# An expert layer whose second half runs one chunk later, with the weight split in two phases

## The chip, the cores and the metric

The kernel runs on one core of a Trainium2 chip. The metric is device time in microseconds (us) of one execution; the time of a kernel is the median of its runs. The core has a matrix engine (TensorE, PE in the rows), three engines for elementwise work (VectorE or DVE, ScalarE or ACT, GpSimd or POOL), and SyncE (SP), which here only issues transfers.

## What is computed

1250 rows of 1024 numbers pass a graph convolution and then a layer with eight experts. Every row is sent to two of the eight experts, and each expert has two matrices with a gelu between them:

```python
logits = flat @ router_w.T + router_b
topk_vals, topk_idx = jax.lax.top_k(logits, TOP_K)
topk_w = jax.nn.softmax(topk_vals, axis=-1)
out = jnp.zeros_like(flat)
for e in range(n_exp):
    cw = jnp.sum(jnp.where(topk_idx == e, topk_w, 0.0), axis=-1)
    y = jax.nn.gelu(flat @ w1[e].T + b1[e], approximate=False)
    y = y @ w2[e].T + b2[e]
    out = out + y * cw[:, None]
out = out.reshape(b, s, h) + hidden_states
return _layernorm(out, ln_w, ln_b)
```

The change concerns only this loop over the experts. The 2500 pairs of row and expert make 312 rows per expert on average.

## The kernel before

Graph convolution and routing take the first 400 us. The expert stage then works in chunks of 384 rows (three tiles of 128). With the inputs here each expert has exactly one chunk, so that there are eight, numbered 0 to 7 as their experts. For each chunk:

- GpSimd gathers the rows (`gather`, L497, three indirect transfers) and their routing weights (`gather_weights`, L491). There is one buffer for the rows, so the gather of chunk c+1 waits until chunk c has been turned (`x4_done`).
- TensorE turns the rows (`turn4`, L1547): eight slices, six matmuls each, in two PSUM banks. ScalarE copies the high half of a slice (`turned`, L754), VectorE the low half (L1199).
- `up` (L1551) is the first layer: 96 matmuls in three f16 products, as wide as the expert needs. The code stands four times, for the widths 296, 312, 336 and 384, each copy behind an `If` (L1599).
- ScalarE takes the gelu (L780), and VectorE splits the result into a high and a low half (L1236, L1237).
- `down` (L1571) is the second layer, six groups k = 0 to 5 of twelve matmuls. In it stand the turns of the next chunk: two slices ahead of the groups and one behind each. VectorE adds the bias and multiplies by the routing weight (L1248, L1252), and GpSimd adds the three tiles into DRAM (L544).

Weights arrive as eight pieces per expert of 512 KB each in four staging slots (SP, L633). ScalarE makes the high half (`piece_hi`, L760), VectorE the low half (`piece_lo`, L1210), and that frees the slot. Pieces 0 to 3 are the first matrix, 4 to 7 the second. During chunk c all eight pieces of expert c+1 are made: four at its start, four in its `down`.

On TensorE the code of an expert (`expert`, L1605) reads its plan word, waits for the weights and runs `chunk` in a `Fori(c0, c1)`, here once. The code of experts 1, 6 and 7 stands by itself; that of 2 and 3 is the body of a loop that runs twice, and so serves 4 and 5 too. Ahead of expert 1 stands an `If(more)` round a loop with one `chunk` for more chunks of expert 0, and ahead of the last chunk an `If(c_last > c0)` round a loop with a whole `chunk`. Neither is entered with these inputs.

Of the kernel before, what the change touches and what calls it, by code (L numbers as in the profile page):

```python
# [13 lines left out]
ds = bass.ds  # L14
# [12 lines left out]
NE = 8  # L27
# [30 lines left out]
EARLY = 4  # L58
# [24 lines left out]
def build(nc, x, src, dst, dst_rows, wst, b, router_w, router_b, b1, b2, ln_w, ln_b,  # L83
          x2_rows, cw_rows, acc_rows, slot_table, out):
    ctx = ExitStack()
    with ctx:
# [125 lines left out]
        ids_first = sb("ids_first", [P, len(FIRST)], I32)  # L212
        cw_next = sb("cw_next", [P, CT * NE], F32)
        cw_chunk = sb("cw_chunk", [P, CT * NE], F32)
# [9 lines left out]
        assert at + FK * CH // 2 <= NT * NP * 3 // 4  # L224
        y_out = [work[:, i * D:(i + 1) * D] for i in range(CT)]
# [49 lines left out]
        cw_in = sem("cw_in")  # L275
        cw_stored = sem("cw_stored")
# [110 lines left out]
        def _(pool):  # L387
# [126 lines left out]
            c_last = pool.value_load(last_chunk[:], min_val=NE - 1, max_val=MAXC - 3)  # L514

            def chunk(c, first, last=False):
                st4.enter(2 * c)
                if not last:
                    for i in range(CT):
                        pool.wait_ge(gathered[i], 16 * c + 16)  # L520
                    pool.wait_ge(cw_in, 16 * CT * (c + 1))
                    settle(pool)
                    chunk_ids(c + 1, ids)
                    if not first:
                        pool.wait_ge(x4_done, DK * c + DK)
                        settle(pool)
                    gather(gx)
                    pool.wait_ge(cw_copied, c + 1)
                    settle(pool)
                    gather_weights()  # L530
                if first:
                    add_lnb(NT - 2)
                    add_lnb(NT - 1)
                else:
                    for i in range(CT):
                        pool.wait_ge(added[i], 16 * c)
                    pool.sem_inc(rows_added, 1)
                if last:
                    pool.sem_inc(last_adds, 1)
                chunk_ids(c, ids_out)  # L540
                for i in range(CT):
                    pool.wait_ge(y_ready, CT * c + (i + 1))
                    settle(pool)
# [3 lines left out]
                    if last:  # L547
                        pool.wait_ge(added[i], 16 * c + 16)
                        pool.sem_inc(last_adds, 1)

            chunk(0, True)
            with pool.Fori(1, c_last) as c:
                chunk(c, False)
# [1150 lines left out]
```

## Time and profile before

| | us |
|---|---|
| median of 3 runs | 799.15 |
| lowest and highest | 798.77 and 800.33 |
| profiled execution, first to last instruction | 794.9 |
| TensorE busy | 606.8 |
| VectorE busy | 557.5 |
| ScalarE busy | 234.0 |
| GpSimd busy | 268.2 |

The span of the profiled execution is 4.25 us below the median; the rest of a run lies around the span. The three fields to read in a row of the order of time are the start, the length of the group, and in brackets how long the engine was idle before it and who released it.

### The profile page before, as it was taken

To read this page: it belongs to the slowest core of one execution; us is meant where nothing else is said; L and a number is where in the kernel's file an instruction comes from. 1 tells how busy PE (TensorE), PEld (TensorE's weight loads), DVE (VectorE), ACT (ScalarE), POOL (GpSimd) and SP (SyncE) were. 2 spreads that over 40 slices of the span, in tenths; PEclk is the share of its full clock that TensorE was granted. 3 is DMA by queue.
4 is the path that set the end of the run, shared out by engine and by line. 5 is a ranking of instruction groups with operands and counts; after the bars stand their busy time and mean duration, and the time that the engine had idled before them with its cause. 6 is when DMAs were issued, how large, how long until landed. Compare 5 with 4: busy or idle time off the path is not lost.

```text
span 794.9 us, 12609 instructions
## 1 busy us (share of the span) xinstructions
PE 606.8 (76%) x3974; PEld 331.4 (42%) x3975; DVE 557.5 (70%) x1281; ACT 234.0 (29%) x317; POOL 268.2 (34%) x205
## 2 busy tenths in 40 slices
PE   0578999999999999995769499797799649778000
PEld 0234554444454454442554256363456325344000
DVE  6888999999986599999856357475557362705560
ACT  5411111111114123343523234242334231301550
POOL 5622222210120137867453415151515150301081
PEclk9999999999999999998688799898899789979555
DMA  6870000000001723343473909394939299413895
GB/s 219 313 279 1 1 0 0 0 0 0 0 1 55 291 88 127 134 159 127 144 240 86 314 12 277 125 273 145 277 116 279 105 277 383 63 23 74 235 183 116
DMA packets 36039, 110.12 MB, mean 139 GB/s; under 512 B 9057, under 2 KB 9470, under 8 KB 35966
## 3 DMA queue, kind: packets, MB, share of 16 engines
q1 hardware_dynamic: 25054, 74.38, 25.8%
q0 software_dynamic: 9760, 30.52, 17.4%
q10 hardware_dynamic: 1152, 4.19, 1.5%
q8 instruction: 52, 0.85, 0.4%
q14 instruction: 21, 0.17, 0.1%
HBM read 72.27 MB, written 36.81 MB: 137 GB/s over the span
## 4 chain that ended last, share of the span: by engine, by line
PE 50%; DVE 20%; DMA 10%; issue 9%; POOL 4%; ACT 2%; DVEq 1%; POOLq 1%; SPq 0%; ACTq 0%
PE ps L1380 11%; DMA counts<-x_rows,ids 5%; PE ps L1585 5%; PE ps L1586 5%; PE ps L1587 5%; PE ps L1415 4%; PE ps L1417 3%; PE ps L1416 3%; PE ps L1565 3%; PE ps L1566 3%; PE ps L1567 3%; POOL out_dram L562 2%; PE ps L1547 2%; DMA acc_rows<-work,ids_out 2%; DVE last_ends L1123 2%
## 5 line engine op out<-in xcount | busy, mean ns | idle before, releaser
L958 DVE TENSOR_SCALAR wbuf<-early,src_f 128x1250 f16<-128x1250 f16 (+1 forms) x172 | 112.3, 653 | 7.4 <-issue 6.9
L544 POOL DMA_INDIRECT acc_rows<-work,ids_out x24 | 47.5, 1981 | 206.3 <-DVE work L1252 192.9
L1380 PE MATMUL ps<-wbuf 128*128 128x512 f16 x516 | 103.5, 356 | 16.0 <-DVE wbuf L959 15.8
L429 POOL TENSOR_TENSOR work<-work 128x1024 f16<-128x1024 f32 x19 | 40.4, 2127 | 216.8 <-ACT work L669 150.8
L1565 PE MATMUL ps<-counts,wbuf 128*128 128x296 f16 (+4 forms) x256 | 76.6, 305 | 39.4 <-issue 33.0
L1210 DVE SCALAR_TENSOR_TENSOR wbuf<-stage,wbuf 128x1024 f16<-128x1024 f32 x56 | 67.0, 1218 | 21.2 <-ACT wbuf L760 21.2
L1380 PEld LDWEIGHTS ps<-wbuf 128*128 128x128 f16 x516 | 47.5, 101 | 71.8 <-DVE wbuf L959 34.7
L1566 PE MATMUL ps<-counts,wbuf 128*128 128x296 f16 (+4 forms) x256 | 76.5, 304 | 0.4 <-issue 0.4
L1474 PE MATMUL ps<-wbuf,counts 128*128 128x512 f16 x200 | 75.8, 379 | 0.5 <-DVE wbuf L1036 0.5
L1567 PE MATMUL ps<-counts,wbuf 128*128 128x296 f16 (+4 forms) x256 | 76.2, 303 | 0.0
L1585 PE MATMUL ps<-wbuf,counts 128*128 128x512 f16 x192 | 76.1, 396 | 0.0
L1475 PE MATMUL ps<-wbuf,counts 128*128 128x512 f16 x200 | 75.8, 379 | 0.0
L1586 PE MATMUL ps<-wbuf,counts 128*128 128x512 f16 x192 | 75.8, 395 | 0.0
L1587 PE MATMUL ps<-wbuf,counts 128*128 128x512 f16 x192 | 75.5, 393 | 0.0
L760 ACT ACTIVATE wbuf<-stage 128x1024 f16<-128x1024 f32 x56 | 57.6, 1048 | 24.9 <-DMA stage<-wst_in 14.1
L754 ACT ACTIVATE counts<-ps 128x384 f16<-128x384 f32 (+1 forms) x64 | 29.2, 463 | 119.1 <-PE ps L1547 112.2
L1415 PE MATMUL ps<-wbuf 128*128 128x512 f16 x160 | 60.7, 379 | 1.3 <-DVE wbuf L983 1.3
L1417 PE MATMUL ps<-wbuf 128*128 128x512 f16 x160 | 60.7, 379 | 0.0
L1416 PE MATMUL ps<-wbuf 128*128 128x512 f16 x160 | 60.7, 379 | 0.0
L1236 DVE CAST counts<-counts 128x384 f16<-128x384 f32 x32 | 11.8, 370 | 67.1 <-ACT counts L780 67.1
L1248 DVE SCALAR_TENSOR_TENSOR work<-ps,wbuf 128x512 f32<-128x512 f32 x48 | 33.2, 691 | 35.1 <-PE ps L1587 32.8
L959 DVE TENSOR_SCALAR wbuf<-early,dst_f 128x128 f16 (+1 forms) x172 | 56.0, 325 | 0.0
(266 smaller groups left out, 1109.7 us busy)
## 6 DMA issues: line engine op xcount, KB each, us to landing
stage<-wst_in SPq DMA_DIRECT2D x72, 512.0 KB, 6.9
t<-x_in SPq DMA_DIRECT2D x2, 4096.0 KB, 15.0
acc_rows<-work SPq DMA_DIRECT2D x10, 512.0 KB, 3.3
x_rows<-work SPq DMA_DIRECT2D x10, 512.0 KB, 2.7
out_dram<-t SPq DMA_DIRECT2D x10, 512.0 KB, 12.5
wbuf<-b_in ACTq DMA_DIRECT2D x8, 512.0 KB, 8.2
wbuf<-acc_rows SPq DMA_DIRECT2D x8, 512.0 KB, 7.2
x_rows<-early SPq DMA_DIRECT2D x3, 512.0 KB, 5.6
```

The costliest lines, as they stand in the source:

```text
L958: v.tensor_scalar(onehots[:, u * OHW:u * OHW + w], iota16[:, 0:w], src_f[:, ds(k, 1)], None, ALU.is_equal)
L1380: ins = mm(count_ps[:, lo:lo + w], onehots[:, u * OHW + NP:(u + 1) * OHW], onehots[:, u * OHW + lo:u * OHW + lo + w], start=start, stop=Fa ...
L1415: mm(o, x_hi, w_hi[:, ws], start=(k == 0), stop=False)
L1416: mm(o, x_hi, w_lo[:, ws], start=False, stop=False)
L1417: ins = mm(o, x_lo, w_hi[:, ws], start=False, stop=(k == DK - 1))
L1474: mm(o, ct_hi[:, cs], hs[:, at:at + HALF], start=(m == 0), stop=False, skip_group_check=True)
L1565: mm(o, w_hi[:, ws], x_hi, start=(j == 0), stop=False)
L1566: mm(o, w_hi[:, ws], x_lo, start=False, stop=False)
L1567: ins = mm(o, w_lo[:, ws], x_hi, start=False, stop=(j == DK - 1))
L1585: mm(down_ps[n], y_hi[:, ys], w_hi[:, ws], start=(f == 0), stop=False)
L1586: mm(down_ps[n], y_hi[:, ys], w_lo[:, ws], start=False, stop=False)
L1587: ins = mm(down_ps[n], y_lo[:, ys], w_hi[:, ws], start=False, stop=(f == FK - 1))
```

## The change

`down` of chunk c-1 now runs behind `up` of chunk c, in one `step(c)`. It turns chunk c+1, so that all turns are finished after group 2 of 6 and not after group 5. Chunk 1 is turned by itself ahead of the first step. GpSimd asks for the rows of the following chunk behind the first of its three adds, in the middle of `down`, and no longer behind the third. VectorE drains `down` of chunk c-1 and then splits the gelu of chunk c. A second copy of the routing weights (`cw_turned`) holds them until they are needed.

Pieces 0 to 3 of the next expert are split in groups 2 to 5 of the `down` in a step, and pieces 4 to 7 at the beginning of the expert's own step. On TensorE the first chunk of an expert is a straight `step` with the four widths; further chunks are behind an `If(c1 > c0 + 1)` round a loop with a whole `step` of fixed width. For the last expert, where the last chunk may be its first, an `If(c_last > c0)` with such a loop stands between the last two `down`.

The parts for GpSimd and TensorE, and the core of that for ScalarE and VectorE:

```diff
+            def step(c, first=False, more=True):
+
+                if not first:
+                    for i in range(CT):
+                        pool.wait_ge(added[i], 16 * c - 16)
+                    pool.sem_inc(rows_added, 1)
+                chunk_ids(c - 1, ids_out)
+                scatter(c - 1, 0)
+                if more:
+                    next_rows(c + 2)
+                for i in range(1, CT):
+                    scatter(c - 1, i)
+                if more:
+                    next_weights(c + 2)
+
...
+            next_rows(1)
+            next_weights(1)
+            add_lnb(NT - 2)
+            add_lnb(NT - 1)
+            next_rows(2)
+            next_weights(2)
+            step(1, True)
+            with pool.Fori(2, c_last - 1) as c:
                 st4.enter(2 * c)
...
+                step(c)
+            st4.enter(2 * c_last - 2)
+            step(c_last - 1, more=False)
+            st4.enter(2 * c_last - 1)
+            step(c_last, more=False)
+            st4.enter(2 * c_last)
+            for i in range(CT):
+                pool.wait_ge(added[i], 16 * c_last)
+            pool.sem_inc(rows_added, 1)
+            pool.sem_inc(last_adds, 1)
+            chunk_ids(c_last, ids_out)
+            for i in range(CT):
+                scatter(c_last, i)
+                pool.wait_ge(added[i], 16 * c_last + 16)
+                pool.sem_inc(last_adds, 1)
...
+            def step(c, e, h, own=False, following=False, turn=True):
+
+                if own:
+                    for j in range(HALFP, PIECES):
+                        piece_hi(e - 1, j, e_hi[h])
+                gelus(c, e)
+                if turn:
+                    for j in range(DK):
+                        turned(c + 1, j)
+                        if following and 2 <= j < 2 + HALFP:
+                            piece_hi(e, j - 2, e_hi[1 - h])
+
...
-                            piece_lo(e, EARLY + k - 1, split)
-                if last:
-                    return
-                dve.wait_ge(y_ready, c * CT + CT)
+                        if turn and k < 3:
+                            turned(c + 2, 2 * k + 2)
+                            turned(c + 2, 2 * k + 3)
+                        if pieces is not None and k >= 2:
+                            piece_lo(pieces[0], k - 2, pieces[1])
+
...
+            def step(c, e, h, turn=True, pieces=None):
+
+                down_out(c - 1, e, h, turn, pieces)
+                y_split(c, y_hi, y_lo)
+                shift_weights(c)
+
+            def expert(e, h, before_in, own_in):
                 plan = dve.value_load(plans[0:1, ds(e, 1)], min_val=0, max_val=PLAN ** 2 * 4 - 1)
-                c0, c1 = plan // (4 * PLAN), plan // 4 % PLAN
-                dve.wait_ge(b2_in[h], pair * 16 + 16)
+                c0, c1 = plan // (4 * PLAN) + 1, plan // 4 % PLAN
+                own = e_hi[h], e_lo[h]
+                for j in range(HALFP, PIECES):
+                    piece_lo(e - 1, j, own)
+                dve.wait_ge(b2_in[1 - h], before_in)
                 if isinstance(e, int) and e == NE - 1:
...
                 else:
-                    chunk(c0, e, h, split)
+                    step(c0, e - 1, 1 - h, pieces=(e, (e_hi[1 - h], e_lo[1 - h])))
...
-            def down(c, w_hi, w_lo, last=False):
-
-                if not last:
-                    turn4(c + 1, 0)
-                    turn4(c + 1, 1)
+            def down(c, w_hi, w_lo, y_hi=y_hi, y_lo=y_lo, turn=True):
+
+                if turn:
+                    turn4(c + 2, 0)
+                    turn4(c + 2, 1)
...
@@ -1586,10 +1655,12 @@
                             mm(down_ps[n], y_hi[:, ys], w_lo[:, ws], start=False, stop=False)
                             ins = mm(down_ps[n], y_lo[:, ys], w_hi[:, ws], start=False, stop=(f == FK - 1))
                         ins.then_inc(down_done, 1)
-                        if not last:
-                            turn4(c + 1, k + 2)
-
-            def chunk(c, e, h, width=None, last=False):
+                        if turn and k < 3:
+                            turn4(c + 2, 2 * k + 2)
+                            turn4(c + 2, 2 * k + 3)
+
+            def step(c, h, hd, width=None, turn=True):
+
                 pe.wait_ge(gelu_done, c * FK + FK)
...
-                if not isinstance(e, int) or e:
-                    pe.wait_ge(e_lo_done, e * PIECES)
-                down(c, e_hi[h], e_lo[h], last)
+                down(c - 1, e_hi[hd], e_lo[hd], turn=turn)
 
             def expert(e, h):
                 plan = pe.value_load(plans[0:1, ds(e, 1)], min_val=0, max_val=PLAN ** 2 * 4 - 1)
-                c0, c1, width = plan // (4 * PLAN), plan // 4 % PLAN, plan % 4
-                pe.wait_ge(e_lo_done, e * PIECES - FK)
+                c0, c1, width = plan // (4 * PLAN) + 1, plan // 4 % PLAN, plan % 4
+                pe.wait_ge(e_lo_done, e * PIECES - HALFP)
                 settle(pe)
                 if isinstance(e, int) and e == NE - 1:
                     c_last = pe.value_load(last_chunk[:], min_val=NE - 1, max_val=MAXC - 3)
+                    step(c0, h, 1 - h, width, turn=False)
+                    pe.wait_ge(e_lo_done, e * PIECES)
                     with pe.If(c_last > c0):
-                        with pe.Fori(c0, c_last) as c:
-                            chunk(c, e, h, width)
-                    chunk(c_last, e, h, width, True)
+                        with pe.Fori(c0 + 1, c_last + 1) as c:
+                            for j in range(DK):
+                                turn4(c, j)
+                            pe.wait_ge(gelu_done, c * FK + FK)
+                            up(c, e_hi[h], e_lo[h])
+                            down(c - 1, e_hi[h], e_lo[h], y_last_hi, y_last_lo, turn=False)
+                    down(c_last, e_hi[h], e_lo[h], y_last_hi, y_last_lo, turn=False)
                 else:
-                    with pe.Fori(c0, c1) as c:
-                        chunk(c, e, h, width)
+                    step(c0, h, 1 - h, width)
+                    with pe.If(c1 > c0 + 1):
+                        pe.wait_ge(e_lo_done, e * PIECES)
+                        settle(pe)
+                        with pe.Fori(c0 + 1, c1) as c:
+                            step(c, h, h)
...
@@ -1635,14 +1714,15 @@
             for j in range(2):
                 turn_first(j, range(len(FIRST), CT)).then_inc(x4_done, 1)
             up(0, e_hi[0], e_lo[0], first=FIRST_CH)
-            down(0, e_hi[0], e_lo[0])
+            for j in range(DK):
+                turn4(1, j)
             pe.wait_ge(ranges2_done, 1)
             pe.wait_ge(plans_done, 1)
             more = pe.value_load(ranges2[0:1, 3, 0:1], min_val=0, max_val=1)
             end = pe.value_load(ranges2[0:1, 1, 0:1], min_val=1, max_val=MAXC - 2)
             with pe.If(more):
                 with pe.Fori(1, end) as c:
-                    chunk(c, 0, 0)
+                    step(c, 0, 0)
             expert(1, 1)
```

Three places in the built program show what moves. On TensorE, the end of the `down` of expert 6 and the beginning of expert 7, before (L1547 is the last turn, `last_chunk` the number of the last chunk):

```order
L1547 MATMUL ps<-ident,counts 128x128 x5
L1617 ISA
L1617 COMPARE_AND_BRANCH
L1606 TENSOR_LOAD plans
L1606 ISA x2
L1611 TENSOR_LOAD last_chunk [waits e_lo_done]
L1611 ISA x2
L1612 REGISTER_ALU
L1612 COMPARE_AND_BRANCH
```

The same place now. The branch of L1693 stands directly behind the last group of `down` and leads over a loop with 216 matmuls (96 of `up`, 72 of `down`, 48 of turns), of which the first is seen here:

```order
L1655 MATMUL ps<-wbuf,counts 128x512
L1656 MATMUL ps<-wbuf,counts 128x512
L1693 ISA
L1693 COMPARE_AND_BRANCH
L1696 UNCONDITIONAL_BRANCH [waits e_lo_done]
L1696 ISA
L1626 ISA [waits gelu_done]
L1634 MATMUL ps<-counts,wbuf 128x384 [waits x4_lo_done]
```

Such a branch now follows every `down` of experts 1 to 6, where before the program ran on from one expert's code into the next. Its target is the line of L1675 that reads the next plan:

```order
L1696 REGISTER_ALU
L1696 COMPARE_AND_BRANCH
L1693 UNCONDITIONAL_BRANCH
L1675 TENSOR_LOAD plans
L1675 ISA x2
L1680 TENSOR_LOAD last_chunk [waits e_lo_done]
L1680 ISA x2
L1664 ISA
L1670 REGISTER_ALU [waits gelu_done]
L1670 COMPARE_AND_BRANCH
```

On GpSimd, the body of the loop over the chunks, before (L497 gathers rows, L491 routing weights, L544 adds a tile of results):

```order
L497 DMA counts<-x_rows,ids 128x1024 [waits x4_done]
L497 DMA counts<-x_rows,ids 128x1024 x2
L491 DMA cw_next<-cw_rows,ids 128x8 [waits cw_copied]
L491 DMA cw_next<-cw_rows,ids 128x8 x2
L502 ISA [waits added2,added0,added1]
```

And now, where the gather (L502) has moved between the first and the second of the adds (L541):

```order
L541 DMA acc_rows<-work,ids_out 1664x1024 [waits y_ready]
L524 ISA
L525 REGISTER_ALU [waits gathered2,gathered1,gathered0]
L507 ISA [waits cw_in]
L507 TENSOR_LOAD chunk_at
L507 ISA x2
L508 ISA
L508 COPY ids<-slot_ids 128x3
L76 REGISTER_ALU
L529 REGISTER_ALU [waits pool_step4]
L502 DMA counts<-x_rows,ids 128x1024 [waits x4_done]
L502 DMA counts<-x_rows,ids 128x1024 x2
```

The gather is now issued when one tile of results is out; the adds of the second and third tile stand behind it.

## Rows read from the trace of the kernel before

**Rows 1.** The page: busy time of the engines, and the chain by engine.

```profile
PE 606.8 (76%) x3974; PEld 331.4 (42%) x3975; DVE 557.5 (70%) x1281; ACT 234.0 (29%) x317; POOL 268.2 (34%) x205
...
PE 50%; DVE 20%; DMA 10%; issue 9%; POOL 4%; ACT 2%; DVEq 1%; POOLq 1%; SPq 0%; ACTq 0%
```

**Rows 2.** Busy time by windows: start:end, length, engines, TensorE clock, DMA share, GB/s.

```profile
268.00:363.00 95.00, 89.26 (x695) 46.51 (x694) 85.83 (x248) 30.49 (x37) 57.87 (x33) 1.00 0.40 151
437.40:449.20 11.80, 0.51 (x7) 0.32 (x5) 7.57 (x17) 4.50 (x5) 7.47 (x7) 0.75 0.99 283
483.50:523.20 39.70, 33.30 (x219) 19.95 (x216) 23.78 (x39) 13.92 (x20) 13.68 (x11) 0.91 0.67 202
```

**Rows 3.** TensorE in order of time: first matmul of `up`, chunks 1, 2, 4, 6, 7.

```profile
449.22 0.44 PE L1565 MATMUL ps<-counts,wbuf 128*128 128x312 f16 x1 [11.31 <-issue]
...
483.91 0.29 PE L1565 MATMUL ps<-counts,wbuf 128*128 128x296 f16 x1
...
567.95 0.42 PE L1565 MATMUL ps<-counts,wbuf 128*128 128x296 f16 x1 [5.61 <-DVE wbuf L1210]
...
654.96 0.50 PE L1565 MATMUL ps<-counts,wbuf 128*128 128x384 f16 x1 [11.58 <-issue]
...
700.67 0.46 PE L1565 MATMUL ps<-counts,wbuf 128*128 128x336 f16 x1 [10.11 <-issue]
```

**Rows 4.** The same view: turns between `up` and `down`, chunks 2, 3, 4, 5.

```profile
500.28 0.56 PE L1547 MATMUL ps<-ident,counts 128*128 128x128 f16 x4 [4.13 <-issue]
503.11 1.04 PE L1547 MATMUL ps<-ident,counts 128*128 128x128 f16 x8 [2.27 <-DMA counts<-x_rows,ids]
...
537.73 0.29 PE L1547 MATMUL ps<-ident,counts 128*128 128x128 f16 x2 [1.31 <-DMA counts<-x_rows,ids]
...
542.83 1.04 PE L1547 MATMUL ps<-ident,counts 128*128 128x128 f16 x8 [2.14 <-DMA counts<-x_rows,ids]
...
584.32 0.28 PE L1547 MATMUL ps<-ident,counts 128*128 128x128 f16 x2 [1.70 <-issue]
...
619.51 0.60 PE L1547 MATMUL ps<-ident,counts 128*128 128x128 f16 x4 [4.72 <-issue]
```

**Rows 5.** Instruction queue: whole run, then windows 268:363, 438:449.5, 562:568, 690:701.

```profile
q8 instruction: 52, 0.85, 0.4%
...
q8 instruction: 7, 0.11, 0.5%
...
q8 instruction: 2, 0.03, 1.0%
...
q8 instruction: 1, 0.02, 1.0%
...
q8 instruction: 3, 0.05, 1.7%
```

**Rows 6.** GpSimd in order of time: last add of chunk 1, gather of chunk 3.

```profile
485.77 1.54 POOL L544 DMA_INDIRECT acc_rows<-work,ids_out  x1 [3.58 <-DVE work L1252]
...
488.45 1.37 POOL L497 DMA_INDIRECT counts<-x_rows,ids  x1 [0.93 <-POOL ids L503]
...
492.35 0.94 POOL L497 DMA_INDIRECT counts<-x_rows,ids  x1 [0.30 <-issue]
```

**Rows 7.** VectorE in order of time, end of the `down` of chunk 1.

```profile
482.44 1.22 DVE L1210 SCALAR_TENSOR_TENSOR wbuf<-stage,wbuf 128x1024 f16<-128x1024 f32 x1
483.77 0.69 DVE L1248 SCALAR_TENSOR_TENSOR work<-ps,wbuf 128x512 f32<-128x512 f32 x1
484.50 0.49 DVE L1252 TENSOR_SCALAR work<-work,cw_chunk 128x512 f32<-128x512 f32 x1
484.91 0.55 DVE L1199 TENSOR_TENSOR counts<-ps,counts 128x384 f16<-128x384 f32 x1
```

**Rows 8.** TensorE by line and form: `up` of chunk 2, then of chunk 4.

```profile
L1565 PE MATMUL ps<-counts,wbuf 128*128 128x296 f16 x32 | 9.3, 289 | 0.0
...
L1565 PE MATMUL ps<-counts,wbuf 128*128 128x296 f16 x32 | 10.4, 325 | 5.6 <-DVE wbuf L1210 5.6
```

More of the change, by code:

```diff
@@ L224, in build @@
         assert at + FK * CH // 2 <= NT * NP * 3 // 4
+        half = FK * CH // 2
+        y_last_hi, y_last_lo = [early[:, i * half:(i + 1) * half].bitcast(F16) for i in range(2)]
         y_out = [work[:, i * D:(i + 1) * D] for i in range(CT)]
@@ L513, in _ @@
             pool.wait_ge(chunks_done, 1)
-            c_last = pool.value_load(last_chunk[:], min_val=NE - 1, max_val=MAXC - 3)
-            def chunk(c, first, last=False):
-                st4.enter(2 * c)
-                if not last:
[L519 to L537, printed above, removed]
-                if last:
[L539 to L543, printed above, removed]
-                    g.indirect_dma_start(out=acc_rows, out_offset=bass.IndirectOffsetOnAxis(
-                        ap=ids_out[:, i:i + 1].bitcast(U32), axis=0), in_=y_out[i], in_offset=None,
-                        compute_op=ALU.add).then_inc(added[i], 16)
-                    if last:
-                        pool.wait_ge(added[i], 16 * c + 16)
-                        pool.sem_inc(last_adds, 1)
@@ L771, in _, with gelus @@
                 turned(0, j, FIRST_CH)
-            def chunk(c, e, split, first=False, last=False):
-                if split is not None and not first:
-                    for j in range(EARLY):
-                        piece_hi(e, j, split)
+            def gelus(c, e):
                 for f in range(FK):
                     act.wait_ge(up_done, c * FK + (f + 1))
+                    if not isinstance(c, int) or c:
+                        act.wait_ge(y_lo_done, c * FK + (f + 1 - FK))
                     settle(act)
@@ L1226, in _, with y_split @@
             v.tensor_copy(plans[:], plans_f[:]).then_inc(plans_done, 1)
-            def chunk(c, e, h, split, first=False, last=False):
-                st4.enter(c * LINKS4)
-                if split is not None and not first:
-                    for j in range(EARLY):
-                        piece_lo(e, j, split)
+            def y_split(c, hi, lo):
+                st4.enter(c * FK)
                 for f in range(FK):
@@ L1637, in _ @@
             up(0, e_hi[0], e_lo[0], first=FIRST_CH)
-            down(0, e_hi[0], e_lo[0])
+            for j in range(DK):
+                turn4(1, j)
             pe.wait_ge(ranges2_done, 1)
```

162 lines of the change are left out of this document (99 added, 63 removed).

## The prediction

> **What bounds the kernel now.** I read the page first, for the engine that the chain of waits rests on: TensorE has half of the chain and is busy for 76% of the span [rows 1]. Then the windows by stage. In one chunk of the expert stage (chunk 2, 39.7 us) TensorE is busy for 33.3 us, VectorE for 23.8 and GpSimd for 13.7 [rows 2], so no other engine is near its limit, and what a change can win here is TensorE's idle time. Third, TensorE in order of time, for where it is idle. There are two kinds of place.
>
> Behind `up`, ahead of `down`: chunk 2 waits 4.13 and then 2.27 us, chunk 3 waits 1.31 us, again 2.28 (a row not shown) and 2.14, chunk 4 1.70, chunk 5 4.72 [rows 4]. Rows that name the gather are what this change is about. The rest reads "issue": nothing in the profile released the engine.
>
> Ahead of `up`: chunk 2 starts without a wait, and so do 3 and 5. But chunk 1 waits 11.31 us, chunk 4 5.61, chunk 6 11.58, chunk 7 10.11 [rows 3], 38.6 us together. Three of them are "issue" as well. The fourth names a split of weights, which can't be it: TensorE wants 28 split pieces there, and 32 had been counted at the end of chunk 3. What these four have in common is in the program: each stands where TensorE branches over or back across much code (over the unused chunk loop ahead of expert 1; back to the head of the pair loop for expert 4; over three of the four width copies for expert 6; over the last loop and two copies for expert 7). Experts 2 and 5 run straight on. Fourth view, the transfers of short windows. The instruction queue moved 52 packets of 16 KB in the run. In a straight stretch of 95 us it moved 7 for 695 matmuls [rows 2, 5], one per some 100 to 120 matmuls, since a few were branched over. In the wait of chunk 1 it moved 2 packets, in that of chunk 4 one, in that of chunk 7 three, of which the last is the next block already [rows 5]. So I read these waits as instruction blocks fetched one after the other, **5.5 us for each** (38.6 over 7 blocks: 2, 1, 2, 2). The mean DMA share was 0.99 in the first [rows 2], with gathers and weights in the same engines.
>
> By the Trainium skill ("Runtime: NRT & Kernel Launch", Instruction fetch mechanics) code comes in blocks of 16 KiB, prefetch is purely sequential, and "a taken branch whose target isn't in the current 2-page window" must first fetch its target. Its block size and the waits at far branches agree with the trace. By the same section crossing a block is "mostly hidden", which holds for chunk 2 and not for these four; were it true of the new branches too, the sum would be that of rival A below.
>
> **The change part by part.** *The new branch.* Every `down` of experts 1 to 6, and the first of the last two, now ends in a branch over 216 matmuls, about 1.8 to 2 blocks. Two of these places had a far branch already in some form (ahead of expert 1; ahead of chunk 7, where the skipped loop has only moved). New are the waits ahead of chunks 2, 3, 4, 5, 6 and ahead of the last `down`: 6 blocks. A second cost stands behind it. A block fetched on demand has no successor in store, so a branch that was free before no longer is: the jump over the first width copy for chunk 3 (none to be seen now), and the first such jump for chunks 6 and 7. That is 3 more. Chunks 2, 4 and 5 use the first copy, whose end is in the next block; there I take 0.5 for all together. Sum 9.5 x 5.5 = **+52 us**. Bounds: 6 blocks at 4 us (the wait of chunk 2 behind `up`, the quietest single one [rows 4]) give 24, 12 at 5.8 (chunk 6 [rows 3]) give 70.
>
> *Overlap.* TensorE's queue runs some matmuls ahead, and the fetch of the block behind the current one may be under way when the branch comes: **-5**, from 0 to -12.
>
> *The gather.* Before, it was issued 4.7 us behind the last matmul of `down`, after the third add (485.77, then 488.45), and the last of the three at 492.35, to be used at 503.11 [rows 4, 6]. Now the turns are over after group 2, and `down` has three groups of some 2.75 us more, so the gather starts about 10 us earlier and lands within `up`. The waits that name it, 1.31 + 2.28 + 2.14 + 2.27 and 2.03 for chunk 5 (a row not shown), are 10 us. But behind `up` the three unused width copies are still branched over, 1.7 us for chunk 4, where no gather was late [rows 4], and 4 to 5 for chunks 2 and 5. In chunk 3 such a wait appears when the gather goes. I take **-6**, bounds -10 and 0.
>
> *The gelu.* Its way into `down` (split on VectorE) is hidden now. It was not last where a gather or a block was, so nothing is won beyond that.
>
> *Turning chunk 1 alone.* Between groups a turn costs TensorE 0.34 us, 2.7 for eight. Alone it goes by the copies on ScalarE and VectorE (0.55 us each [rows 7]) and the handovers in two banks, some 0.85 us each, 6.8 together: **+4**, at least +1.7 by VectorE alone.
>
> *The clock.* Chunk 4 has the same 96 matmuls of width 296 as chunk 2. Chunk 2's took 12.24 us (483.91 to 496.15, which is 500.28 less the wait), chunk 4's 14.67 (567.95 to 582.62) [rows 3, 4], and the mean of one was 325 ns, not 289 [rows 8]. This is what a wait of 5 us ahead costs in clock: 2.4 us for each of chunks 2, 3, 5, and 1 for the last `down`: +8. The first groups of `down` lose less by the gathers that are gone: -2. Together **+6**.
>
> *The weights.* Pieces 0 to 3 of the next expert are split in groups 2 to 5, so the last one is ready only after 0.69 + 0.49 + 1.22 = 2.4 us of VectorE behind `down` [rows 7]. TensorE's `up` waits for it: 2.4 x 6 = 14 us if nothing covers it. The block fetch (5.5) does, so **0**. Pieces 4 to 7 queue behind it on VectorE, with the split of the gelu (about 4 us) before and 4.9 us of their own, ahead of the copies of the next turns. That is 12 to 14 us behind `down`, and `up` ends 18 us or more behind it: covered. VectorE and GpSimd get two copies of 128x24 and no work worth counting. GpSimd's adds of tiles 1 and 2 stand behind the gather now, and their buffer is wanted a whole `up` later.
>
> *The tail.* The last three adds are serial as before. The first of them now also waits for the last add of chunk 6, issued only when the first of the two `down` is over; with the first two groups of the next and a fetch between (about 11 us) I take it as landed: **0**, up to +4.
>
> Sum: 52 - 5 - 6 + 4 + 6 = +51 us. 794.9 + 51 = 845.9, and with the 4.25 us around the span **850 us**.
>
> **The rivals.** *A, branches are hidden (faster).* TensorE may have enough code in store, or the fetch may run in the shadow of `down`. For it: chunk 3 jumps over a width copy without a wait. Against it: the four waits sit at the far branches, with a packet in each. Then the sum is -10 for the gathers, -3 for the clock, +4 for the turn, and the wait for piece 3 comes out at chunks 2, 3, 5 (3 x 2.4 = 7), while the waits behind `up` that a late gather covered become visible or not (0 to -9): 797 down to 788, say 792. It decides if a new branch costs less than about 0.5 us. *B, half price.* Only the six demanded blocks are paid, in a quieter DMA, since the gather is spread: 24 + 6 - 2 us, 820 to 830. *C, the gain doesn't show.* The gather isn't the last one even now: where a block is waited for behind `up`, removing it moves nothing. This adds 6 us to my forecast. *D, weights late.* If the second halves land later than the 9 us I assume, VectorE comes late to the turns in each of six steps; 3 us each would be +18, 868. Against it: 4 to 6 us of cover by the sum above, which the longer waits ahead of `up` make larger.
>
> **How the numbers follow.** A difference under 0.2% can't be told from none here. My forecast with B, C and D as variants of one mechanism has 0.90; within it the blocks number 6 to 12 and cost 4 to 5.8 us. A has 0.10, of which 0.02 within 0.2% and 0.08 faster. The range starts at 808 (six blocks at 4 us, all overlap, gathers at their best, half of the clock: 24 - 12 - 10 + 4 + 3 = +9) and ends at 876 (the upper bound of the blocks, 70, with 6 more for the clock and turn). A lies outside.
>
> **What would show it.** Right: TensorE's first matmul of `up` waits 5 to 8 us for chunks 2 and 5, 10 to 13 for 3 and 4, some 20 for 6 and 15 for 7, all "issue" or with a releaser long done, and some 5 us between the last two `down`; the instruction queue moves about ten packets more than 52; waits that name the gather under 3 us in total. Wrong: chunks 2, 3, 5 start `up` within 3 us of `down`; or waits of TensorE that end with VectorE's copies of turns, which would be D.

## The result, and the profile after

| | us | runs |
|---|---|---|
| before, median | 798.96 (796.77 to 800.33) | 4 |
| after, median | **837.68** (833.5 to 838.86) | 4 |
| ratio | 1.0466, 95% from 1.0431 to 1.0500 | |
| span of the profiled execution, before and after | 794.9 and 837.2 | |

The change makes the kernel 4.7% slower. The forecast was 850, within 808 to 876.

First the page of the kernel after: the engines' busy time and the instruction queue, to be read beside [rows 1] and [rows 5].

```profile
PE 614.6 (73%) x3974; PEld 334.6 (40%) x3975; DVE 560.8 (67%) x1291; ACT 232.6 (28%) x317; POOL 261.2 (31%) x205
...
q8 instruction: 62, 1.02, 0.5%
```

TensorE runs the same 3974 matmuls and its span is 42.3 us longer, of which 7.8 are matmuls that took longer. The rest is idle time. The instruction queue moved exactly ten blocks more than the 52 of before. Next, TensorE in order of time: the first matmul of `up` (now L1634) for chunks 1 to 7, with the idle time ahead of it in brackets.

```profile
432.76 0.44 PE L1634 MATMUL ps<-counts,wbuf 128*128 128x312 f16 x1 [9.94 <-issue]
...
470.79 0.43 PE L1634 MATMUL ps<-counts,wbuf 128*128 128x296 f16 x1 [4.33 <-issue]
...
521.74 0.44 PE L1634 MATMUL ps<-counts,wbuf 128*128 128x312 f16 x1 [8.97 <-DVE wbuf L1253]
...
566.85 0.42 PE L1634 MATMUL ps<-counts,wbuf 128*128 128x296 f16 x1 [10.94 <-DVE wbuf L1253]
...
609.35 0.30 PE L1634 MATMUL ps<-counts,wbuf 128*128 128x296 f16 x1 [3.09 <-DVE wbuf L1253]
...
669.18 0.50 PE L1634 MATMUL ps<-counts,wbuf 128*128 128x384 f16 x1 [19.23 <-issue]
...
721.02 0.46 PE L1634 MATMUL ps<-counts,wbuf 128*128 128x336 f16 x1 [15.15 <-issue]
```

They sum to 71.65 us, where before it was 38.6 [rows 3]: **+33.0**. Chunks 2, 3 and 5 started without a wait before, and now wait 4.33, 8.97 and 3.09. The name of the split (L1253) in the row of chunk 3 is a coincidence, as VectorE shows at that place: the last of the four pieces that `up` needs is ready at 513.93 + 1.22 = 515.15, 6.6 us before TensorE starts. The next split belongs to the other matrix. For chunk 4 it is a coincidence too (ready at 558.30, 8.6 us before).

```profile
513.93 1.22 DVE L1253 SCALAR_TENSOR_TENSOR wbuf<-stage,wbuf 128x1024 f16<-128x1024 f32 x1
...
520.43 2.36 DVE L1253 SCALAR_TENSOR_TENSOR wbuf<-stage,wbuf 128x1024 f16<-128x1024 f32 x2 [1.38 <-ACT wbuf L790]
```

For chunk 5 the name is the true one. Its last piece is ready at 607.43 + 1.22 = 608.65, and TensorE starts 0.70 us later:

```profile
607.43 1.22 DVE L1253 SCALAR_TENSOR_TENSOR wbuf<-stage,wbuf 128x1024 f16<-128x1024 f32 x1
```

The instruction queue fits this. In the seven waits it moved 2, 1, 2, 2, 0, 3 and 2 packets, 12 together, where the four waits of before had 7. The rows are those of chunks 2 (466.46 to 470.79) and 6 (649.95 to 669.18); for chunk 5 (606.26 to 609.35) there is none.

```profile
q8 instruction: 1, 0.02, 1.3%
```

```profile
q8 instruction: 3, 0.05, 1.0%
```

Behind `up` the gather is no longer named [rows 4]. The largest of the waits left there, at chunks 2 and 5, stand where the unused copies of `up` are branched over, and read "issue" (run 5, with two copies, has no such wait):

```profile
491.69 0.39 PE L1616 MATMUL ps<-ident,counts 128*128 128x128 f16 x2 [5.69 <-issue]
...
629.51 0.50 PE L1616 MATMUL ps<-ident,counts 128*128 128x128 f16 x3 [6.08 <-issue]
```

All such waits are 18.9 us (0.97, 5.69, 1.55, 4.65, 6.08), where 22.8 stood before: **-3.8**.

The last two `down` hold a wait of another kind. The rows are those of TensorE, VectorE and GpSimd at that place:

```profile
762.25 0.39 PE L1654 MATMUL ps<-wbuf,early 128*128 128x512 f16 x1 [3.88 <-DVE work L1292]
...
761.51 0.69 DVE L1292 SCALAR_TENSOR_TENSOR work<-ps,wbuf 128x512 f32<-128x512 f32 x1 [7.15 <-POOLq L577]
...
754.82 1.55 POOL L541 DMA_INDIRECT acc_rows<-work,ids_out  x1 [3.62 <-DVE work L1296]
762.21 0.19 POOL L508 COPY ids_out<-slot_ids 128x3 int32 x1 [5.84 <-issue]
```

GpSimd issues the last add of chunk 6 at 754.82. It reads the only result buffer. VectorE may not write there until the add has landed, and meanwhile both PSUM banks of `down` are full, so TensorE stands for 3.9 us.

Together, up to the last matmul (before 732.97, after 774.48, +41.5):

| part | us |
|---|---|
| waits ahead of `up` | +33.0 |
| waits behind `up` | -3.8 |
| chunk 1 turned alone (415.80 to 422.82, 7.0 where 2.7 stood in a `down`) | +4.3 |
| wait in the last `down` | +3.9 |
| `up` of chunks 1 to 7 slower by the clock (101.1 to 107.5 us) | +6.4 |
| groups of `down` faster by the clock (7.3 to 6.1 us above 18.39 each) | -1.2 |
| rest of the first and the last `down` (gather waits, clock) | -1.5 |

The parts sum to +41.1; 0.4 us are in none of them.

### The profile page after: what moved, and what is told of

It reads as the page before. It is cut to its first block, busy times and chain, and to the rows that moved or that the text cites. A ratio compares the mean times of both kernels' runs of the same rounds, so it can differ in the third digit from the quotient of the medians.

```text
span 837.2 us, 12646 instructions
## 1 busy us (share of the span) xinstructions
PE 614.6 (73%) x3974; PEld 334.6 (40%) x3975; DVE 560.8 (67%) x1291; ACT 232.6 (28%) x317; POOL 261.2 (31%) x205
## 4 chain that ended last, share of the span: by engine, by line
PE 53%; DVE 21%; issue 9%; DMA 8%; POOL 3%; ACT 2%; DVEq 1%; SPq 0%; ACTq 0%; POOLq 0%
PE ps L1449 11%; PE ps L1654 5%; PE ps L1656 4%; PE ps L1655 4%; PE ps L1634 4%; PE ps L1635 4%; PE ps L1636 4%; PE ps L1484 3%; PE ps L1486 3%; PE ps L1485 3%; DMA acc_rows<-work,ids_out 3%; PE ps L1616 3%; DVE wbuf L1253 2%; POOL out_dram L591 2%; DMA stage<-wst_in 2%
## 5 line engine op out<-in xcount | busy, mean ns | idle before, releaser
L1634 PE MATMUL ps<-counts,wbuf 128*128 128x296 f16 (+4 forms) x256 | 79.3, 315 | 72.6 <-issue 48.6
L541 POOL DMA_INDIRECT acc_rows<-work,ids_out x24 | 39.7, 1655 | 203.0 <-DVE work L1296 186.6
L1238 DVE TENSOR_TENSOR counts<-ps,counts 128x384 f16<-128x384 f32 (+1 forms) x64 | 32.5, 520 | 98.3 <-ACT counts L784 97.7
L1253 DVE SCALAR_TENSOR_TENSOR wbuf<-stage,wbuf 128x1024 f16<-128x1024 f32 x56 | 67.4, 1220 | 32.9 <-ACT wbuf L790 32.9
L1635 PE MATMUL ps<-counts,wbuf 128*128 128x296 f16 (+4 forms) x256 | 79.3, 315 | 0.0
L1636 PE MATMUL ps<-counts,wbuf 128*128 128x296 f16 (+4 forms) x256 | 78.8, 313 | 0.0
L1543 PE MATMUL ps<-wbuf,counts 128*128 128x512 f16 x200 | 75.7, 379 | 0.5 <-DVE wbuf L1074 0.5
L1544 PE MATMUL ps<-wbuf,counts 128*128 128x512 f16 x200 | 75.8, 379 | 0.0
L1654 PE MATMUL ps<-wbuf,counts 128*128 128x512 f16 x168 | 65.8, 392 | 0.0
L1655 PE MATMUL ps<-wbuf,counts 128*128 128x512 f16 x168 | 65.2, 388 | 0.0
L1656 PE MATMUL ps<-wbuf,counts 128*128 128x512 f16 x168 | 65.2, 388 | 0.0
L1634 PEld LDWEIGHTS ps<-counts,wbuf 128*128 128x128 f16 x256 | 27.1, 106 | 86.9 <-issue 75.9
```

The costliest lines, as they stand in the source:

```text
L1253: v.scalar_tensor_tensor(lo[:, j * D:(j + 1) * D], stage[:, s * D:(s + 1) * D], WSCALE, hi[:, j * D:(j + 1) * D], ALU.mult, ALU.subtract). ...
L1634: mm(o, w_hi[:, ws], x_hi, start=(j == 0), stop=False)
L1635: mm(o, w_hi[:, ws], x_lo, start=False, stop=False)
L1636: ins = mm(o, w_lo[:, ws], x_hi, start=False, stop=(j == DK - 1))
L1654: mm(down_ps[n], y_hi[:, ys], w_hi[:, ws], start=(f == 0), stop=False)
L1655: mm(down_ps[n], y_hi[:, ys], w_lo[:, ws], start=False, stop=False)
```

## The experiments

The theory (F): the loss is instruction blocks fetched at the new branches. The rivals: the order of the change itself costs (its waits for weights, turns and adds), of which the wait for the split of weights is called W; or a branch as such costs. Each ratio is to runs of the kernel before that were taken beside the run.

**1. The change without its new branches** (`e1_after_noif`). Experts 1 to 6 lose the loop for further chunks on TensorE, so further chunks of an expert would not be computed; the inputs have none.

```diff
                     step(c0, h, 1 - h, width)
-                    with pe.If(c1 > c0 + 1):
-                        pe.wait_ge(e_lo_done, e * PIECES)
-                        settle(pe)
-                        with pe.Fori(c0 + 1, c1) as c:
-                            step(c, h, h)
```

> The changed kernel, without the loop for further chunks of experts 1 to 6 on TensorE alone (216 matmuls and the branch over them, five pieces of code; none is entered with these inputs, so the result is the same). VectorE and ScalarE keep theirs. Theory F (the waits ahead of the first layer are instruction blocks fetched behind far branches): the waits of chunks 2, 3 and 5 fall from 4.3, 9.0 and 3.1 us to the 2.4 us of the last split of weights, chunk 4 from 10.9 to about 5.6, chunk 6 from 19.2 to about 12, chunk 7 from 15.2 to 6 to 10; with the clock 803 us (795 to 812), and about 10 packets fewer than 62 on the instruction queue. Theory W (the split of weights, which the profile names for chunks 3, 4 and 5): those waits stay as they are, 832 to 838 us.

Measured: 805.09 us, ratio to before 1.0081 (1.0046 to 1.0116), 51 blocks instead of 62. Three of TensorE's rows, chunks 2, 5 and 6:

```profile
471.19 0.30 PE L1634 MATMUL ps<-counts,wbuf 128*128 128x296 f16 x1 [3.08 <-DVE wbuf L1253]
...
596.54 0.30 PE L1634 MATMUL ps<-counts,wbuf 128*128 128x296 f16 x1 [3.08 <-DVE wbuf L1253]
...
644.91 0.50 PE L1634 MATMUL ps<-counts,wbuf 128*128 128x384 f16 x1 [9.30 <-DVE wbuf L1253]
```

The waits ahead of `up` fall from 71.65 to 41.1 us, and the time by 32.6. So the branches carry the loss. But without them the order of the change still isn't faster than before. A wait of 3 to 4 us stands ahead of chunks 2 to 5, and 1.27 to 7.04 behind `up`, 20.7 us together, where 22.8 stood before. Ahead of chunks 2 and 5 it is the split (W): no packet of the instruction queue moved in these two waits, and TensorE starts 0.69 us behind the end of the split.

**2. The branch alone, in the kernel before** (`e2_before_if`). The same never-entered `If`, round a loop with a whole `chunk` (216 matmuls), behind each expert's own loop.

```diff
                     with pe.Fori(c0, c1) as c:
                         chunk(c, e, h, width)
+                    with pe.If(c1 > c0 + 1):
+                        pe.wait_ge(e_lo_done, e * PIECES)
+                        settle(pe)
+                        with pe.Fori(c0 + 1, c1) as c:
+                            chunk(c, e, h)
```

> The kernel before, with one addition on TensorE alone: behind the chunk loop of experts 1 to 6 stands the branch over a loop with a whole further chunk (216 matmuls), never entered. Order of work, gathers, weights and the other engines are as before. Theory F: chunks 2, 3 and 5 start their first layer with waits of 4 to 9 us that they do not have now, chunks 4, 6 and 7 wait longer; 820 to 845 us, 832 likeliest, about 10 instruction packets more. Theory W or any cost of the new order: 797 to 801 us, no new wait.

Measured: 817.97 us, ratio 1.0211 (1.0173 to 1.0249), 63 blocks (the profiled execution, of which the rows are, took 825.46). TensorE, `up` of chunks 2, 3 and 4:

```profile
491.48 0.42 PE L1565 MATMUL ps<-counts,wbuf 128*128 128x296 f16 x1 [5.26 <-DVE wbuf L1210]
...
538.99 0.44 PE L1565 MATMUL ps<-counts,wbuf 128*128 128x312 f16 x1 [9.71 <-issue]
...
585.95 0.43 PE L1565 MATMUL ps<-counts,wbuf 128*128 128x296 f16 x1 [12.91 <-issue]
```

The waits ahead of `up` are 75.9 us, +37.3 over before, with nothing of the change but its branch. The net loss by the medians is only 19 us, below the range that was expected (820 to 845 us), since during these waits the gather lands: the waits behind `up` fall from 22.8 to 9.1 us. In the profiled execution, the longest of the five, the span is 28.9 us over before: 23.6 us of these waits, and 5.5 us more of busy TensorE (612.3 for 606.8). The branch takes back here what the change's earlier gather would have won; that is rival C, seen from the other side.

**3. The same branch over little code** (`e3_before_if_small`). The loop body is six matmuls and not 216.

```diff
-                            chunk(c, e, h)
+                            turn4(c, 0)
```

> As the kernel before with the added branch, but the loop that it leads over has 6 matmuls and not 216. Theory F (distance counts, not the branch): 797 to 806 us, waits of chunks 2, 3 and 5 under 1 us. If the branch itself cost (the sequencer stopping at each of six): the same 5 us each as with the large loop, about 825 us.

Measured: 795.06 us, ratio 0.9934 (0.9903 to 0.9965), 53 blocks. Chunks 2, 3 and 5 start without a wait, as before; chunk 6 waits less than half as long:

```profile
481.78 0.29 PE L1565 MATMUL ps<-counts,wbuf 128*128 128x296 f16 x1
...
647.88 0.50 PE L1565 MATMUL ps<-counts,wbuf 128*128 128x384 f16 x1 [5.54 <-issue]
```

So the branch costs nothing; the distance does. Chunk 6 went from 11.58 to 5.54, chunk 4 from 5.61 to 4.51, and chunk 7 from 10.11 to 12.85. A shift of the code against the limits of the blocks would do that, but no run isolates it.

**4. The kernel before with two copies of `up`** (`e4_before_w2`). Experts of width 296 and 312 take 336.

```diff
-WIDTHS = 296, 312, 336, CH
+WIDTHS = 336, CH
```

> The kernel before with two width copies of the first layer (336 and 384) and not four: an expert's code is 336 matmuls and not 528. Six first layers get wider (296 or 312 to 336), 7 us more matmul time by the rows of before. Theory F: the waits of chunks 1, 4, 6 and 7 (38.6 us) fall to about 12, those behind the first layer that read issue go, and the clock gives back some 6: 769 us (760 to 782), and under 45 packets on the instruction queue. If code length doesn't matter: 806 us.

Measured: 774.54 us, ratio 0.9667 (0.9631 to 0.9703), 33 blocks. The waits ahead of `up` are 5.59 and 4.99 and otherwise none, although the copies do more arithmetic. What remains is now the gather alone, as TensorE's turns of chunk 3 show:

```profile
534.80 0.29 PE L1547 MATMUL ps<-ident,counts 128*128 128x128 f16 x2 [3.17 <-DMA counts<-x_rows,ids]
537.32 1.03 PE L1547 MATMUL ps<-ident,counts 128*128 128x128 f16 x8 [2.23 <-DMA counts<-x_rows,ids]
```

All these waits, behind `up` of five chunks, are 24.3 us. This is the time that the change was able to win, and that the blocks had hidden. By the code an expert has 312 matmuls here and 504 before, not the 336 and 528 of the expectation; the difference is the same.

**5. The change with two copies, its branches kept** (`e5_after_w2`). The same edit, made in the kernel after.

> The changed kernel with two copies of `up` (widths 336 and 384) and not four; experts of width 296 and 312 take 336. All branches of the change stay. Theory: the 33 us that the changed kernel waits longer ahead of `up` are instruction blocks, 71.7 us of such waits in all (the changed kernel's trace). The code that is jumped over shrinks by two copies, so the waits ahead of chunks 6 and 7 (19.2 and 15.2) fall to 5 to 10 each, those behind `up` (18.9 in five places) to under 8; the far branch behind each `down` stays and costs 4 to 9 us ahead of chunks 2 to 5 as now. Time about 800 us (785 to 812). Rival (the copies cost nothing, the branch alone does it): over 825 us, since narrower widths are given up.

Measured: 790.25 us, ratio 0.9871 (0.9791 to 0.9952), 52 blocks. The waits ahead of chunks 6 and 7 fell from 19.2 and 15.2 to 4.21 and 3.83 (with 2.14 more inside the `up` of chunk 6), those behind `up` to none. But chunk 4 still waits, longer than the 4 to 9 us expected:

```profile
559.53 0.46 PE L1634 MATMUL ps<-counts,wbuf 128*128 128x336 f16 x1 [11.95 <-issue]
...
596.81 0.46 PE L1634 MATMUL ps<-counts,wbuf 128*128 128x336 f16 x1 [3.76 <-issue]
```

**6. Two copies and no branches** (`e6_noif_w2`). As in 1 no further chunks are computed, those of the last expert included, whose `If` is gone too.

> The two-copy kernel of the run before, without the branches on TensorE that lead over unused loops (experts with a second chunk would not be computed; the inputs here have none). What is left against the kernel before with two copies (774.5 us) is the order of the change itself: no waits for the gather behind `up` (they are some 20 us there), but the wait of `up` for pieces 0 to 3 of the weights, about 3 us ahead of each of six chunks (3.0 to 3.9 in the run without branches and with four copies), +18, chunk 1 turned alone +4, the wait for the last add of chunk 6 in the last `down` +4, some clock for the new waits. Sum about +5: 775 to 782 us. If the waits of 3 us named after VectorE's split were blocks too, they would be gone for some chunks, and the time 765 or less.

Measured: 765.00 us, ratio 0.9593 (0.9527 to 0.9659), 32 blocks. Chunk 4 now waits as all others do:

```profile
503.31 0.31 PE L1634 MATMUL ps<-counts,wbuf 128*128 128x336 f16 x1 [3.07 <-DVE wbuf L1253]
...
538.46 0.31 PE L1634 MATMUL ps<-counts,wbuf 128*128 128x336 f16 x1 [3.07 <-DVE wbuf L1253]
```

The waits were forecast rightly (3.07 to 3.11 ahead of chunks 2 to 5), the sum 10 to 17 us too high. By its time alone the run could not tell, since 765 or less had been written down for the other reading, that these waits are blocks; run 7 decides. The largest part of what I had left out is the clock. For four whole chunks (before with two copies from 477.4, this one from 463.5), the windows show length, busy times and, third from the end, TensorE's granted clock:

```profile
477.40:636.40 159.00, 137.99 (x865) 79.30 (x864) 95.41 (x153) 56.08 (x80) 56.54 (x44) 0.92 0.68 198
...
463.50:607.40 143.90, 131.64 (x864) 77.35 (x864) 95.93 (x156) 54.03 (x80) 54.79 (x44) 0.98 0.72 220
```

The same matmuls (four times 216) are 6.4 us shorter: in run 4 the first groups of `down` behind a wait for the gather ran at the lower clock (in chunk 3 a matmul shows 0.63 us from 538.15 on, and 0.38 from 542.65 on).

**7. The same with the pieces split earlier** (`e7_noif_w2_early`). VectorE makes pieces 0 to 3 of the next expert behind groups 1 to 4 of `down`, not 2 to 5.

```diff
-                        if pieces is not None and k >= 2:
-                            piece_lo(pieces[0], k - 2, pieces[1])
+                        if pieces is not None and 1 <= k <= HALFP:
+                            piece_lo(pieces[0], k - 1, pieces[1])
```

> As the run before, but VectorE splits pieces 0 to 3 of the next expert behind groups 1 to 4 of `down` and not 2 to 5. It isolates the wait ahead of `up`: if it is for the piece, six waits of about 3 us fall to under 1 us, and the time falls by 12 to 18 us against the run before (about 760). If it is a block of instructions, or if VectorE then comes late to the turns in groups 1 and 2, under 4 us less or even more.

Measured: 745.87 us, ratio 0.9348 (0.9279 to 0.9418). The last split ahead of chunk 3 and the start of its `up`, first in run 6, then here:

```profile
501.40 1.22 DVE L1253 SCALAR_TENSOR_TENSOR wbuf<-stage,wbuf 128x1024 f16<-128x1024 f32 x1
```

```profile
493.53 1.22 DVE L1253 SCALAR_TENSOR_TENSOR wbuf<-stage,wbuf 128x1024 f16<-128x1024 f32 x1
...
495.44 0.31 PE L1634 MATMUL ps<-counts,wbuf 128*128 128x336 f16 x1 [0.84 <-DVE wbuf L1253]
```

In run 6 `up` started at 503.31, 0.69 us behind the end of the split (502.62). Here it starts 0.69 us behind it too (494.75), while the wait is 0.84 and not 3.07. So here the name in the brackets is the true one. Chunks 6 and 7 still wait 1.30 and 2.50, so not all six waits fell under 1 us; the time fell by 19.1 us, a little more than the 12 to 18 expected. Four chunks from 461.93 on took 131.4 us, at a granted clock of 1.00:

```profile
461.93:593.33 131.40, 128.29 (x864) 76.03 (x864) 95.00 (x156) 53.92 (x80) 59.47 (x45) 1.00 0.78 240
```

**8. A version that computes every case** (`e8_general`). The straight step is the body of the loop over an expert's chunks, and `down` finds its half of the weights by an offset in a register, so that nothing stands behind it to be branched over. That it computes further chunks rightly is read from its code: with these inputs no expert has a second chunk.

```diff
-                    step(c0, h, 1 - h, width)
-                    with pe.If(c1 > c0 + 1):
-                        pe.wait_ge(e_lo_done, e * PIECES)
-                        settle(pe)
-                        with pe.Fori(c0 + 1, c1) as c:
-                            step(c, h, h)
+                    with pe.Fori(c0, c1) as c:
+                        later = (c - c0 + (PLAN - 1)) // PLAN
+                        step(c, h, None, width, at=(BUF1 - later * BUF1 if h == 0 else later * BUF1), own=e)
```

> A version of the change that computes every case and has no far branch behind `down`: the chunks of an expert run in one loop with the straight step in it, and `down` takes its half of the weights by an offset in a register. Two copies of `up`, pieces early as in the run before. The `If` between the last two `down` stays. If far branches are what costs, it is within 6 us of the run before (about 760 to 766 us) and about 5% faster than the kernel before; if the branches cost is rather the loop's end and the registers, 10 us or more above it.

Measured: 747.04 us, ratio 0.9346 (0.9282 to 0.9411), 34 blocks, 1.2 us above run 7. Its `If` between the last two `down` is there, and the wait in the last `down` is 4.0 us, beside 3.8 in the two runs without it. A far branch at that place costs nothing beyond the wait for the adds. Run 10 shows it without that wait.

**9. The pieces earlier, all else as changed** (`e9_after_early`). The edit of 7 in the kernel after.

> The changed kernel, all its branches and four copies of `up` kept, but VectorE splits pieces 0 to 3 of the next expert behind groups 1 to 4 of `down` and not 2 to 5. The forecast held that the piece is covered by the block that is fetched. In the changed kernel's trace the last of the four is split 515.15 and `up` starts 521.74; its waits ahead of chunks 2 and 5 are 4.3 and 3.1, where the piece (2.4 us of VectorE and a handover, 3.1 in the run without branches) may be last. If covered everywhere: 837 us, no change; if it is last at chunks 2 and 5 alone: 1 to 3 us less (835 to 837); if the wait for the piece is behind all six, 10 us or more less, as in the kernel without branches (19 us there).

Measured: 837.16 us, ratio 1.0477 (1.0415 to 1.0540). No change. The waits ahead of `up` sum to 71.5 us, beside 71.65. Chunk 5, where the split had been last, now has its piece at 607.14 and waits all the same:

```profile
610.39 0.30 PE L1634 MATMUL ps<-counts,wbuf 128*128 128x296 f16 x1 [3.41 <-issue]
```

The split is done 3.25 us before that start, and the one packet of the instruction queue near it moved just ahead of the wait (between 606.0 and 606.5, the wait begins at 606.98). So two waits of about the same length stood there, one over the other. The edit that won 19 us in run 7 wins nothing where a block is fetched at the same place.

**10. A second result buffer for the last chunk** (`e10_general_out`). Run 8, with the last chunk's results in the buffer of the gathered rows.

```diff
                 dve.wait_ge(cw_moved, c + 1)
-                dve.wait_ge(rows_added, c + 1)
+                if rows is y_out:
+                    dve.wait_ge(rows_added, c + 1)
...
-                    down_out(c_last, e, h)
+                    down_out(c_last, e, h, rows=gx)
```

> The general version, and the last chunk's results are written to the buffer of the gathered rows, free by then, so that VectorE doesn't wait there for the adds of the chunk before. The wait of 3.8 to 4.0 us in the last `down` goes. What follows is serial: the adds of the chunk before must land before the first of the last three, whose issue now waits for ids that are copied 0.7 us after VectorE's first drain. So the first of the last adds moves from 675.45 by only some 2 us at most, the last by 2 to 4 us: 743 to 745 us against 747. If nothing changes, the serial adds alone set the end.

Measured: **744.23 us**, ratio 0.9318 (0.9265 to 0.9372), the lowest median. The last two `down` take 31.46 us and not 37.12. GpSimd's last three adds:

```profile
672.26 1.57 POOL L542 DMA_INDIRECT acc_rows<-counts,ids_out  x1 [0.86 <-POOL ids_out L509]
678.93 1.62 POOL L542 DMA_INDIRECT acc_rows<-counts,ids_out  x1 [5.10 <-DMA acc_rows<-counts,ids_out]
689.35 1.55 POOL L542 DMA_INDIRECT acc_rows<-counts,ids_out  x1 [8.79 <-DMA acc_rows<-counts,ids_out]
```

TensorE's wait is gone, 5.7 us with the clock. The first matmul behind the far branch between the two `down` starts 0.41 us after the one ahead of it, where 0.22 is usual:

```profile
661.75 0.38 PE L1663 MATMUL ps<-wbuf,counts 128*128 128x512 f16 x1
662.16 0.39 PE L1661 MATMUL ps<-wbuf,early 128*128 128x512 f16 x1
```

The adds wait for one another, so little of it reaches the end: the ranges of this run and run 8 overlap (742.6 to 747.5, and 744.3 to 747.2).

## Why the prediction was right, and where its terms were off

The measured 837.68 lies inside the range of 808 to 876, which is wide; the forecast of 850 was 12 us too high.

- **Where the loss sits: right, but for chunk 5.** Blocks ahead of `up` at the places named, ten packets more, as forecast. Chunk by chunk, forecast and then measured: chunks 2 and 5, 5 to 8, 4.3 and 3.1; chunks 3 and 4, 10 to 13, 9.0 and 10.9; chunk 6 about 20, 19.2; chunk 7 about 15, 15.2. Chunks 2, 3 and 5 are below what was said, and the wait of chunk 5 ends with the split of weights (0.70 us behind it). At 3.09 us it is only just over the 3 us that were named as a sign of being wrong. Runs 1 and 2 show the cause, by taking the branch away and by setting it alone into the kernel before, and run 3 shows that it is the distance.
- **The blocks: the term that was mis-sized.** 52 less 5 for overlap was forecast; ahead of `up` it came to +33.0, of which 3.1 are the wait of chunk 5. Ten packets more moved, but only five more of them in the waits (12, where 7 stood). In the waits one packet came per 5.7 us (68.6 over 12, without chunk 5), beside the 5.5 of before, so by this count it was the number that was too high, 9.5 forecast and five measured, and half of the added blocks are hidden; the overlap was in the sum, but at a tenth. The count is rough, since a block that moves just ahead of a wait can be what ends it (chunk 5 of run 9). The price isn't a constant either: in run 2 the waits hold 16 packets, 4.7 us for each. Over all added packets it is 3.3 to 3.4 us for each (+33.0 for ten, +37.3 for eleven). Rival B's count of six was nearer than mine, and so was its time of 820 to 830; its price of 4 us was too low. The rows had held a sign of it: behind `up` chunk 4 waits only 1.70 us for the copies it branches over [rows 4], while 4 us was taken as the quietest single block.
- **The block between the last two `down`: wrong.** Forecast 5 us, measured none (run 8 against 6 and 7, and run 10). **The tail: off the other way.** Forecast 0, up to +4; measured +3.9, a wait for the last add of chunk 6, which run 10 removes. I took the add as landed because I counted the fetch as time that passes. The two errors hide each other, and that they do is luck.
- **The gather: right in mechanism.** Forecast -6, measured -3.8. That rival C holds in part is shown by run 4: the true gather waits are 24 us, of which the blocks behind `up` had covered a good deal.
- **Turning chunk 1 alone and the clock: right.** +4 and +4.3; +6 and +5.2 (6.4 - 1.2).
- **The weights: right in the time, thin in the cover.** The wait of 2.4 us for the fourth piece was counted at nothing, under cover of the fetch. Run 9 shows the cover; at chunk 5 there is hardly any to spare, 3.09 us of wait for the piece and 3.41 without it. Runs 1, 6 and 7 show what the piece is worth when the cover goes: 3.1 us at each chunk, and 19 us in the time, with the clock.
- **Rival A is excluded.** Even with the branches gone (run 1) the change was 0.8% slower than before and not faster, because behind `up` waits of 20.7 us stand in the gather's place, and ahead of `up` the wait for the fourth piece shows.
- **The range:** by its own terms the top is 875 (799.15 + 70 + 6), and not 876.

## What to carry to other kernels

Code that isn't run can still cost: count the instructions that each taken branch leads over and the length of a loop's body, and price them in blocks at the place where the engine has nothing queued. When one long wait stands over several shorter ones, remove it first and read the trace again before a reordering is judged: the change was worth +4.7% on the kernel with four copies and, with its branches gone and the pieces split earlier, -3.7% (745.87 to 774.54) on the one with two, or -3.6% (747.04) in the version that keeps further chunks. Before a buffer is wanted a step earlier, look at who frees it.

## What the runs showed of the hardware

**A loop body that is short enough is not fetched again.** The rows are those of the instruction queue over the second round of TensorE's loop over two pairs of experts: in the kernel before (567.9 to 654), in the change with two copies and its branches (548 to 631), and in the kernel before with two copies (560 to 640).

```profile
q8 instruction: 11, 0.18, 0.8%
```

```profile
q8 instruction: 12, 0.20, 1.0%
```

```profile
q8 instruction: 1, 0.02, 0.1%
```

In run 6 (538.4 to 611) there is none at all. By the code the bodies hold 1008, 1056, 624 and 624 matmuls. At one block per 100 to 120 matmuls these are some 8 to 10, 9 to 11, and 5 to 6 blocks. That explains chunk 4, the head of the second round: 5.61 us before, 11.95 in run 5, no wait for a block in runs 4 and 6. By the Trainium skill ("Runtime: NRT & Kernel Launch", Instruction fetch mechanics) TensorE's instruction memory is 128 KiB, filled in blocks of 16 KiB, so eight blocks; the trace agrees that a body of 5 to 6 stays. The same section speaks of two cache lines and of a window of two pages, outside which a taken branch must fetch its target. For the branch back over 5 to 6 blocks that isn't what run 6 shows, since no packet moved. Where the limit lies between 6 and 8 blocks wasn't tried.

**The number of blocks is not the price.** Runs 5 and 6 differ by 20 blocks and by 13.5 us of waits ahead of `up` (26.1 us against run 7, where the wait for the split is nearly gone); the kernel after and run 1 differ by 11 blocks and 30.6 us. In a straight stretch most of a fetch is hidden: 7 blocks moved in 95 us of which TensorE was busy for 89.26 [rows 2, 5]. Ahead of `up`, in the kernel after, five of the ten added blocks moved while TensorE stood. The far branch between the last two `down` is the exception, with 0.2 us in run 10; why it costs nothing there, no run tells.

**Waits cost more than themselves.** With waits of 3.1 us ahead of `up`, two of the four chunks 2 to 5 in run 6 ran their 96 matmuls in 15.5 us and the other two in 13.86; with waits of 0.6 to 0.84 (run 7) all four took 13.85. The time fell by 19.1 us for 12.6 us of waits ahead of `up`.

**One wait stays open.** In every run chunk 1 waits 5.3 us or more ahead of its `up` (5.55 in run 7), and no run tells whether that is a block or a piece of weights. One packet of the instruction queue moved in it in run 7, and two in the kernel after.
